# GpSimd builds 8 of the 32 one-hot groups of three tiles in four

## The chip, the cores and the metric

The kernel runs on one core of a Trainium2 chip. The metric is the device time of one launch in microseconds, from runs of the whole program. Engines go by the profile's names: PE is TensorE's matmul, PEld its weight load, DVE is VectorE, ACT is ScalarE, POOL is GpSimd, SP is SyncE.

## The reference

Input x has 8 x 1024 tokens of 128 numbers. Three layers are applied, each to a layer-normed x and added back: a feed-forward layer (times 0.5), a linear-attention layer with running sums, and the same feed-forward layer again. The feed-forward layer is the larger part:

```python
q = (hidden_states @ w_queries.T).reshape(b, t, 2, h, n)
sim = jnp.einsum('btphn,hkpn->pbthk', q, keys)
sx, ix = jax.lax.top_k(sim[0], k)
sy, iy = jax.lax.top_k(sim[1], k)
...
scores, pos = jax.lax.top_k(all_scores, k)
indices = jnp.take_along_axis(all_idx, pos, axis=-1)
de = down_embed[indices]
ue = up_embed[indices]
ew = jnp.einsum('btd,bthkd->bthk', hidden_states, de)
ew = jax.nn.silu(ew) * jax.nn.softmax(scores, axis=-1)
experts_states = jnp.einsum('bthk,bthkd->btd', ew, ue)
mlp = jax.nn.silu(hidden_states @ w_gate.T) * (hidden_states @ w_up.T) @ w_down.T
return mlp + experts_states
```

Each token picks 8 of 2048 experts in each of 4 heads, so 32 picks with a weight each. An expert's number is split into a (16 values) and b (128 values).

## The kernel before

**Tiling.** The 8192 tokens are 64 tiles of 128 tokens; four tiles are a block, so there are 16 blocks in each of the two feed-forward passes ("schedule" with phase 0 and 1), and the attention layer ("mixing") lies between them. The first blocks and the last two of a pass are written out, the ones between run in a hardware loop that holds two blocks.

**No gather.** The kernel computes the down product of every token with all 2048 experts (PE, `experts_down`, L589 to L591), and puts silu of it into `sg` (ACT, `take_down`, L746). The sparse weights come out of a matmul of one-hot matrices: `hot_b` says for each pick which b it has, `vbd` holds for each pick its weight at its a. `gates` (PE, L613) multiplies them into the PSUM tensor `gate`; `weigh` (DVE, L1035) multiplies `gate` into `sg`; `experts_up` (PE, L627) multiplies `sg` by the up table and sums in `acc`.

**The one-hot.** The picks stand transposed: a tile of 128 tokens has 32 groups (GR), each group with 128 picks, one per partition. `hot_b[:, t % 2, g, :]` is 128 numbers per partition: 1.0 where `iota_b` equals the b of that pick. DVE's `one_hot` (L1024) compares all 32 groups of a tile in one instruction of 4096 elements, from `iota_b` and `b_2` (b written twice over, so that pairs of 16-bit numbers are read together). There are two buffers of `hot_b`, so tile t waits for the matmuls of tile t - 2 (semaphore `g_mm`).

**DVE's order in a block n** (four steps t): `one_hot` of tile t + 1 of the same block; at t = 0 also `residual` (L1040) and `statistics` of block n + 2 (L897 to L902); `weigh` of tile t; and `search` of a tile of block n + 1 (top 8 of 128 keys, L915 and L918). At t = 2 the search stands ahead of `weigh`, and at t = 3 `select` (L925 to L966) does. Then `search(n+2, 0)`, `spread(n+1)` (L973 to L1009, which makes `vw` and the transposed b) and `one_hot(n+1, 0)`.

**PE's order in a block**: `gates` 0, `gates` 1, `experts_up` 0, `experts_down` 2, `experts_up` 1, `gates` 2, `experts_down` 3, `turn` (transpose of block n + 2), `experts_up` 2, `gates` 3, then key products, `experts_down` and the mlp of the next blocks, and `experts_up` 3.

**POOL's order in a block**: `deviation(n+2)` (L821, a power of 4 numbers per partition, after `statistics`), `normalise(n+2)` (L827, L830), `low_part(n+2)` (L834, after ACT has copied the turned block) and the mlp product (L870, after ACT's L758). The last block of the first pass (`is_final`) carries three steps of the mixing layer in between, which begin on POOL with L446.

Engines meet only by semaphores, and each engine takes its instructions in the written order. Here are the functions that the diff touches.

Of the kernel before, what the change touches and what calls it, by code (L numbers as in the profile page):

```python
# [26 lines left out]
P = 128  # L27
TPB = 4
# [15 lines left out]
def emit(nc, x, w_qkv_t, w_swiglu_t, w_out_t, w_queries, keys_t, down_t, up, w_gu_t, w_down_t, out):  # L44
# [5 lines left out]
    with ExitStack() as ctx:  # L50
        def sb(name, shape, dt=F32):
            return ctx.enter_context(nc.sbuf_tensor(name, shape, dt))
# [4 lines left out]
        def sem(name):  # L57
            return ctx.enter_context(nc.semaphore(name))
# [45 lines left out]
        ab = sb("ab", [P, 2, TPB * SL], F16)  # L104
# [3 lines left out]
        ab_t = sb("ab_t", [P, 2, TPB * GR], F16)  # L108
# [18 lines left out]
        carrier = sb("carrier", [P, 16])  # L127

# [37 lines left out]
        hot_d = sem("hot_d")  # L166
        g_mm = sem("g_mm")
# [384 lines left out]
        def _(pe):  # L552
# [49 lines left out]
            def gates(n, t):  # L602

                if t < 2:
                    pe.wait_ge(vbd_in if t else vbd0_in, 64 * (n + 1))
                pe.wait_ge(hot_d, 4 * n + t + 1)
                for h in range(2):
                    wait(pe, sg_d, 8 * n + 2 * t + h - 1)
                    for i in range(16):
                        g = 16 * h + i  # L610
                        o = gate[:, h, i // 8, (i % 8) * 64:(i % 8 + 1) * 64]
                        for part in range(2):
                            mm = pe.matmul(o, hot_b[:, t % 2, g, :],  # L613
                                           vbd[:, t, :, g, part, :],
                                           start=(part == 0), stop=(part == 1))
                    mm.then_inc(g_mm, 1)
# [192 lines left out]
        def _(pool):  # L809
# [44 lines left out]
            def body(base, n, cur, nxt, second, odd):  # L854
                if is_final(n, base):
                    mixing_step(mixing, -3)
                if second and not is_lead(n, base):
                    deviation(n + 2)
                if second and not is_lead(n, base):
                    normalise(n + 2, base)  # L860
                if is_final(n, base):
                    mixing_step(mixing, -2)
                if second and not is_lead(n, base):
                    low_part(n + 2, odd)
# [17 lines left out]
        def _(dve):  # L882
# [86 lines left out]
            def spread(n, odd):  # L969
# [8 lines left out]
                dve.tensor_scalar(ab[:, 0, :], picked[:, 0].rearrange(flat), float(NA - 1), None, ALU.min).then_inc(tail_d, 1)  # L978
# [144 lines left out]
```

## Time and profile before

| | |
|---|---|
| median of 3 runs | 1894.53 us (1893.95 to 1898.67) |
| the profiled execution, its own time | 1896.75 us |
| its span, first to last instruction | 1895.0 us |
| PE / PEld busy | 85% / 76% of the span |
| DVE busy | 94% |
| ACT busy | 42% |
| POOL busy | 19% |
| mean granted TensorE clock | 0.963 of full |

"Busy" is the time in which an engine worked on an instruction, over the whole span. The first pass takes about 59 to 806 us, the mixing layer up to about 1105 us, and the second pass goes to the end.

### The profile page before, as it was taken

The numbers are of one execution on the slowest core, as the hardware profiler recorded it, in microseconds if no ns is written. First come the engines' busy times: TensorE is split into PE (matmuls) and PEld (weight loads), VectorE is DVE, ScalarE is ACT, GpSimd is POOL, SyncE is SP. The second block draws the span as 40 slices with busy tenths as digits, with TensorE's granted clock in tenths as the row PEclk, the third lists the DMA queues.
The fourth block names the chain that finished last, engine by engine and source line by source line (L and its number), as shares of the span: only waits on it lengthen the run. The fifth ranks groups of instructions, "written<-read, shape, count | busy, mean of one in ns | idle before, by whom it ended". The sixth has DMA issues, their size and how long they took to land.

```text
span 1895.0 us, 56943 instructions
## 1 busy us (share of the span) xinstructions
PE 1617.4 (85%) x21680; PEld 1439.4 (76%) x21680; DVE 1775.2 (94%) x7092; ACT 794.8 (42%) x1488; POOL 351.0 (19%) x304
## 2 busy tenths in 40 slices
PE   3898888888989899878888588898888888989897
PEld 1787777777878778877888477787777777878787
DVE  6999999999999999968888699999999999999995
ACT  3434433434444443325676244344433444434431
POOL 3111111111110111036565211111111101111100
PEclk8999999999999999999999789999999999999999
DMA  5111111111111000110000011111111110011111
GB/s 156 24 24 24 24 25 24 25 24 25 25 25 24 13 17 21 24 24 1 0 0 1 1 24 29 30 30 30 30 31 30 30 27 15 23 27 30 30 30 35
DMA packets 34120, 48.92 MB, mean 26 GB/s; under 512 B 4528, under 2 KB 14896, under 8 KB 33712
## 3 DMA queue, kind: packets, MB, share of 16 engines
q1 hardware_dynamic: 33840, 45.11, 9.9%
q8 instruction: 186, 3.05, 0.7%
q14 instruction: 94, 0.77, 0.1%
HBM read 7.34 MB, written 4.19 MB: 6 GB/s over the span
## 4 chain that ended last, share of the span: by engine, by line
DVE 73%; issue 14%; PE 8%; ACT 2%; DVEq 1%; POOL 1%; DMA 1%; SPq 0%; ACTq 0%; POOLq 0%
DVE sg L1035 11%; DVE hot_b L1024 10%; DVE idx_y L918 7%; DVE top_y L915 5%; DVE cand_x L915 4%; DVE idx_x L918 4%; DVE pos L937 4%; DVE vw L1009 3%; DVE score L934 2%; DVE hot_a L1001 2%; PE acc L627 2%; PE gate L347 2%; DVE stats L897 1%; DVE half L962 1%; DVE pick L958 1%
## 5 line engine op out<-in xcount | busy, mean ns | idle before, releaser
L627 PE MATMUL acc<-upw,sg 128*128 128x128 f32 x4096 | 483.0, 276 | 33.0 <-DVE sg L1035 33.0
L627 PEld LDWEIGHTS acc<-upw,sg 128*128 128x128 f32 x4096 | 469.5, 193 | 38.5 <-DVE sg L1035 38.4
L746 ACT ACTIVATE sg<-stream 128x512 f32<-128x512 f32 x512 | 304.5, 598 | 328.3 <-PE stream L591 301.5
L613 PE MATMUL gate<-vbd,hot_b 128*128 128x64 f16 x8192 | 287.7, 199 | 123.4 <-DMA vbd<-vw 65.1
L613 PEld LDWEIGHTS gate<-vbd,hot_b 128*128 128x128 f16 x8192 | 277.0, 102 | 145.8 <-issue 51.6
L589 PE MATMUL stream<-xs,down 128*128 128x128 f16 x2048 | 355.6, 220 | 24.3 <-ACT sim L740 23.8
L590 PE MATMUL stream<-xs,down 128*128 128x128 f16 x2048 | 355.2, 220 | 0.0
L591 PE MATMUL stream<-xs,down 128*128 128x128 f16 x2048 | 355.1, 220 | 0.0
L1035 DVE TENSOR_TENSOR sg<-sg,gate 128x1024 f32<-128x1024 f32 x256 | 300.0, 1213 | 28.7 <-PE gate L613 25.8
L1024 DVE TENSOR_TENSOR hot_b<-iota_b,b 128x4096 f16<-128x4096 f16 x128 | 289.1, 2279 | 0.0
L738 ACT COPY cand_x<-stream 128x64 f32<-128x64 f32 x128 | 26.6, 208 | 487.3 <-DVE idx_y L918 342.4
L589 PEld LDWEIGHTS stream<-xs,down 128*128 128x128 f16 x2048 | 201.9, 99 | 37.0 <-ACT sim L740 29.2
L590 PEld LDWEIGHTS stream<-xs,down 128*128 128x128 f16 x2048 | 201.9, 99 | 7.8 <-issue 0.6
L591 PEld LDWEIGHTS stream<-xs,down 128*128 128x128 f16 x2048 | 201.9, 99 | 0.0
L870 POOL TENSOR_TENSOR act_g<-act_g,act_u 128x1024 f32<-128x1024 f32 x32 | 76.4, 2388 | 478.4 <-ACT act_u L758 478.4
L740 ACT COPY sim<-stream 128x512 f32<-128x512 f32 x256 | 140.6, 593 | 1.2 <-PE stream L579 1.2
L918 DVE FIND_INDEX8 idx_y<-top_y,sim 128x8 uint16<-128x128 f32 x512 | 136.5, 285 | 0.0
L834 POOL TENSOR_TENSOR xs<-x_t,xs 128x512 f16<-128x512 f32 x32 | 37.5, 1172 | 520.0 <-ACT x_t L764 520.0
L577 PE MATMUL stream<-keyw,xs 128*128 128x512 f16 x256 | 101.7, 397 | 30.2 <-issue 17.8
L915 DVE MAX8 cand_x<-sim 128x8 f32<-128x128 f32 x512 | 111.1, 279 | 8.5 <-issue 7.2
L915 DVE MAX8 top_y<-sim 128x8 f32<-128x128 f32 x512 | 109.5, 276 | 0.0
L821 POOL TENSOR_TENSOR rstd<-veps,mhalf 128x4 f32<-128x4 f32 x32 | 32.2, 1008 | 380.0 <-DVE veps L902 380.0
(146 smaller groups left out, 2704.3 us busy)
## 6 DMA issues: line engine op xcount, KB each, us to landing
vbd<-vw SPq DMA_DIRECT2D x128, 192.0 KB, 3.8
vbd<-vw SPq DMA_DIRECT2D x128, 64.0 KB, 2.0
out<-x_all SPq DMA_DIRECT2D x16, 256.0 KB, 3.4
sg<-down_t SPq DMA_DIRECT2D x1, 1024.0 KB, 7.4
x_all<-x SPq DMA_DIRECT2D x1, 512.0 KB, 4.3
sg<-w_gu_t SPq DMA_DIRECT2D x1, 256.0 KB, 5.2
w_qkv<-w_qkv_t SPq DMA_DIRECT2D x1, 192.0 KB, 3.6
sg<-w_queries SPq DMA_DIRECT2D x1, 128.0 KB, 4.1
```

What stands on the lines that cost most here:

```text
L577: pe.matmul(o, xs[:, odd, 0, tok], keyw[:, 0, key], start=True, stop=False)
L589: pe.matmul(o, down[:, 0, e], xs[:, odd, 0, tok], start=True, stop=False)
L590: pe.matmul(o, down[:, 0, e], xs[:, odd, 1, tok], start=False, stop=False)
L591: mm = pe.matmul(o, down[:, 1, e], xs[:, odd, 0, tok], start=False, stop=True)
L613: mm = pe.matmul(o, hot_b[:, t % 2, g, :], vbd[:, t, :, g, part, :], start=(part == 0), stop=(part == 1))
L627: mm = pe.matmul(acc[:, t, :], sg[:, t % 2, a, :], upw[:, a, :], start=False, stop=(a == NA - 1))
L740: act.copy(sim[:, t % 2, j * 512:(j + 1) * 512], keys).then_inc(sim_out, 1)
L746: act.activation(sg[:, t % 2, 4 * j:4 * j + 4, :].rearrange("p a t -> p (a t)"), stream[:, bank(f"down {t}", j), :], ACT.Silu).then_inc(dn ...
L915: dve.max(best, keys).then_inc(top_d, 1)
L918: dve.max_index(where, best, among).then_inc(top_d, 1)
L1024: dve.tensor_tensor(by_pair(hot_b[:, t % 2]), by_pair(iota_b[:, None, :].broadcast_to([P, GR, P])), b_2[:, odd, t * GR:(t + 1) * GR, None, ...
L1035: dve.tensor_tensor(s, s, g, ALU.mult).then_inc(sg_d, 1)
```

## The change

The number of groups that DVE compares is GV = 24 in tiles 1, 2 and 3 of a block, and all 32 in tile 0. POOL compares groups 24 to 31 of tiles 1, 2 and 3, with one instruction for each group: 128 elements, `iota_b` against one number per partition. This number has to be 32 bits wide, so b is kept as 32-bit numbers (`b_id`, `b_t`), while a stays 16 bits wide. Ahead of each eight, POOL does a small addition (`begun`), which carries the waits. PE's `gates` of tiles 1 to 3 wait for both engines (`hot_d` and `hot_p`), and DVE's transpose of b waits until POOL is done with the last one.

```diff
+GV = 24
...
-                dve.transpose(ab_t[:, 0, :], ab[:, 0, :]).then_inc(tail_d, 1)
-                dve.transpose(ab_t[:, 1, :], ab[:, 1, :]).then_inc(tail_d, 1)
+                dve.transpose(a_t[:], a_id[:]).then_inc(tail_d, 1)
+                wait(dve, hot_p, 3 * (n - 1) + 3)
+                dve.transpose(b_t[:], b_id[:]).then_inc(tail_d, 1)
...
                 pe.wait_ge(hot_d, 4 * n + t + 1)
+                if t:
+                    pe.wait_ge(hot_p, 3 * n + t)
...
+            def one_hot(n, t):
+
+                wait(pool, g_mm, 8 * n + 2 * t - 2)
+                pool.tensor_tensor(begun[:, t:t + 1], mhalf[:, 0:1], mhalf[:, 0:1], ALU.add)
+                for g in range(GV, GR):
+                    ins = pool.tensor_scalar(hot_b[:, t % 2, g, :], iota_b[:], b_t[:, t * GR + g:t * GR + g + 1], None,
+                                             ALU.is_equal)
+                ins.then_inc(hot_p, 1)
...
-                if second and not is_lead(n, base):
+                if measured:
                     deviation(n + 2)
-                if second and not is_lead(n, base):
+                if cur:
+                    pool.wait_ge(tail_d, at(n, "b_t"))
+                    pool.wait_ge(g_mm, 8 * n + 1)
+                    one_hot(n, 1)
+                    one_hot(n, 2)
+                if measured:
                     normalise(n + 2, base)
                 if is_final(n, base):
                     mixing_step(mixing, -2)
-                if second and not is_lead(n, base):
+                if cur:
+                    pool.wait_ge(sg_d, 8 * n + 3)
+                    one_hot(n, 3)
+                if measured:
                     low_part(n + 2, odd)
...
+                groups = GV if t else GR
                 wait(dve, g_mm, 8 * n + 2 * t - 2)
-                dve.tensor_tensor(by_pair(hot_b[:, t % 2]), by_pair(iota_b[:, None, :].broadcast_to([P, GR, P])),
-                                  b_2[:, odd, t * GR:(t + 1) * GR, None, :].broadcast_to([P, GR, P // 2, 2]),
+                dve.tensor_tensor(by_pair(hot_b[:, t % 2, 0:groups]),
+                                  by_pair(iota_b[:, None, :].broadcast_to([P, groups, P])),
+                                  b_2[:, odd, t * GR:t * GR + groups, None, :].broadcast_to([P, groups, P // 2, 2]),
                                   ALU.is_equal).then_inc(hot_d, 1)
```

POOL's program, one block of the first pass, as it stands before. The names are those of the tensors: `rstd` is `deviation`, `xn` is `normalise`, `xs` is `low_part`, `act_g` is the mlp product.

```order
L821 TENSOR_TENSOR rstd<-veps,mhalf 128x4 [waits stat_d]
L827 TENSOR_TENSOR xn<-x_all,mv 128x512 [waits xt_d]
L830 TENSOR_TENSOR xn<-xn,rstd 128x512 [waits xm0_d,rstd_d]
L834 TENSOR_TENSOR xs<-x_t,xs 128x512 [waits xcp_d]
L870 TENSOR_TENSOR act_g<-act_g,act_u 128x1024 [waits mlp_out]
```

The same place after the change (the line numbers are those of the changed file):

```order
L828 TENSOR_TENSOR rstd<-veps,mhalf 128x4 [waits stat_d]
L842 TENSOR_TENSOR begun<-mhalf 128x1 [waits g_mm,tail_d]
L844 TENSOR_SCALAR hot_b<-iota_b,b_t 128x128 x8
L842 TENSOR_TENSOR begun<-mhalf 128x1 [waits g_mm]
L844 TENSOR_SCALAR hot_b<-iota_b,b_t 128x128 x8
L834 TENSOR_TENSOR xn<-x_all,mv 128x512 [waits xt_d]
L837 TENSOR_TENSOR xn<-xn,rstd 128x512 [waits xm0_d,rstd_d]
L842 TENSOR_TENSOR begun<-mhalf 128x1 [waits g_mm,sg_d]
L844 TENSOR_SCALAR hot_b<-iota_b,b_t 128x128 x8
L850 TENSOR_TENSOR xs<-x_t,xs 128x512 [waits xcp_d]
L895 TENSOR_TENSOR act_g<-act_g,act_u 128x1024 [waits mlp_out]
```

Two runs of eight compares now stand between `deviation` and `normalise`, and one between `normalise` and `low_part`.

In the last block of the first pass, POOL's program after the change reads as follows; before it, the L451, L438, L447 rows (there L446, L433, L442) followed each other with nothing between them.

```order
L451 TENSOR_TENSOR r<-ve,mhalf 128x8 [waits mstat_d]
L842 TENSOR_TENSOR begun<-mhalf 128x1 [waits g_mm,tail_d]
L844 TENSOR_SCALAR hot_b<-iota_b,b_t 128x128 x8
L842 TENSOR_TENSOR begun<-mhalf 128x1 [waits g_mm]
L844 TENSOR_SCALAR hot_b<-iota_b,b_t 128x128 x8
L438 TENSOR_TENSOR sim<-xn,r 128x512 [waits xm_d]
L447 TENSOR_TENSOR x_all<-x_all,xn 128x512
L451 TENSOR_TENSOR r<-ve,mhalf 128x8 [waits z_d,mstat_d]
```

There the compares of tiles 1 and 2 stand behind the mixing layer's power (`r<-ve,mhalf`), which itself waits for DVE's statistics of that layer (`mstat_d`).

## Rows read from the trace of the kernel before

**Rows 1.** The page, busy us, share of the span and instructions of each engine

```profile
PE 1617.4 (85%) x21680; PEld 1439.4 (76%) x21680; DVE 1775.2 (94%) x7092; ACT 794.8 (42%) x1488; POOL 351.0 (19%) x304
```

**Rows 2.** Busy per window: length, PE, PEld, DVE, ACT, POOL, clock, DMA, GB/s

```profile
59.30:806.10 746.80, 661.56 (x9458) 586.68 (x9458) 738.06 (x3100) 303.15 (x559) 94.88 (x71) 0.98 0.10 23
309.00:359.20 50.20, 43.02 (x598) 37.93 (x599) 49.60 (x211) 18.66 (x35) 6.57 (x5) 0.97 0.10 24
```

**Rows 3.** Waits of the whole trace: us in total, times, longest

```profile
DVE sg L1035 <- PE gate L613: 25.8, 4, 8.5
```

**Rows 4.** Groups by shape, DVE's two-input compares and products: busy us, mean ns

```profile
L1024 DVE TENSOR_TENSOR hot_b<-iota_b,b 128x4096 f16<-128x4096 f16 x128 | 289.1, 2279 | 0.0
L1009 DVE TENSOR_TENSOR vw<-hot_a,w 128x1536 f16<-128x1536 f16 x64 | 58.3, 951 | 0.0
L987 DVE STREAM_TRANSPOSE w_t<-wexp 128x128 f32<-128x128 f32 x32 | 10.0, 312 | 1.1
L989 DVE STREAM_TRANSPOSE ab_t<-ab 128x128 f16<-128x128 f16 x32 | 8.6, 269 | 0.0
```

**Rows 5.** Timeline of DVE, one block (start us, duration us, line)

```profile
308.95 4.49 DVE L1024 TENSOR_TENSOR hot_b<-iota_b,b 128x4096 f16<-128x4096 f16 x2
...
315.47 2.35 DVE L1035 TENSOR_TENSOR sg<-sg,gate 128x1024 f32<-128x1024 f32 x2
...
321.10 2.27 DVE L1024 TENSOR_TENSOR hot_b<-iota_b,b 128x4096 f16<-128x4096 f16 x1
...
328.90 2.27 DVE L1024 TENSOR_TENSOR hot_b<-iota_b,b 128x4096 f16<-128x4096 f16 x1
...
334.46 2.33 DVE L1035 TENSOR_TENSOR sg<-sg,gate 128x1024 f32<-128x1024 f32 x2
```

**Rows 6.** Timeline of PE, the same block

```profile
316.99 2.04 PE L613 MATMUL gate<-vbd,hot_b 128*128 128x64 f16 x64 [0.63 <-DMA vbd<-vw]
...
329.72 2.03 PE L613 MATMUL gate<-vbd,hot_b 128*128 128x64 f16 x64
...
336.85 3.84 PE L627 MATMUL acc<-upw,sg 128*128 128x128 f32 x32 [1.52 <-DVE sg L1035]
```

**Rows 7.** Timeline of POOL, the same block

```profile
315.52 1.01 POOL L821 TENSOR_TENSOR rstd<-veps,mhalf 128x4 f32<-128x4 f32 x1 [12.81 <-DVE veps L902]
316.50 1.04 POOL L827 TENSOR_TENSOR xn<-x_all,mv 128x512 f32<-128x512 f32 x1
```

**Rows 8.** Small POOL instructions: two in a row at the start, and a group

```profile
1.13 0.29 POOL L814 TENSOR_SCALAR_AFFINE_SELECT tri<-ones 128x128 f32<-128x128 f32 x1
1.38 0.29 POOL L816 TENSOR_SCALAR_AFFINE_SELECT ident<-ones 128x128 f32<-128x128 f32 x1
...
L439 POOL TENSOR_TENSOR nrq<-rqk,minus 128x4 f32<-128x4 f32 x16 | 3.2, 202 | 1.3
```

**Rows 9.** Timelines of DVE and of POOL at two places where they overlap

```profile
815.35 2.28 DVE L1024 TENSOR_TENSOR hot_b<-iota_b,b 128x4096 f16<-128x4096 f16 x1
...
815.52 3.61 POOL L446 TENSOR_TENSOR r<-ve,mhalf 128x8 f32<-128x8 f32 x1 [15.29 <-DVE ve L484]
...
798.66 1.65 DVE L978 TENSOR_SCALAR ab<-picked 128x128 f16<-128x128 f32 x1
...
797.88 2.35 POOL L870 TENSOR_TENSOR act_g<-act_g,act_u 128x1024 f32<-128x1024 f32 x1 [44.46 <-ACT act_u L758]
```

**Rows 10.** Single lines: durations ns min/median/max, first and last start us

```profile
L978 DVE TENSOR_SCALAR ab<-picked x32: 162/164/1650, 51.2 to 1846.7; 128x128 f16<-128x128 f32 x32
L925 DVE TENSOR_TENSOR pair<-cand_x,top_y x32: 415/795/1084, 37.4 to 1834.0; 128x256 f32<-128x256 f32 x32
L915 DVE MAX8 top_y<-sim x512: 269/276/284, 17.9 to 1829.7; 128x8 f32<-128x128 f32 x171
L1035 DVE TENSOR_TENSOR sg<-sg,gate x256: 1197/1214/1222, 65.1 to 1886.4; 128x1024 f32<-128x1024 f32 x128
```

**Rows 11.** The block at 459 us: timelines of PE and DVE

```profile
482.37 2.03 PE L613 MATMUL gate<-vbd,hot_b 128*128 128x64 f16 x64
...
484.27 2.33 DVE L1035 TENSOR_TENSOR sg<-sg,gate 128x1024 f32<-128x1024 f32 x2
```

**Rows 12.** The first pass's last block: timelines of PE and DVE

```profile
814.20 3.59 PE L613 MATMUL gate<-vbd,hot_b 128*128 128x64 f16 x64 [3.71 <-DMA vbd<-vw]
...
830.90 2.35 DVE L1035 TENSOR_TENSOR sg<-sg,gate 128x1024 f32<-128x1024 f32 x2 [4.80 <-PE gate L613]
```

More of the change, by code:

```diff
@@ L103, in emit @@
         weights = sb("weights", [P, 2, 2, TPB, P])
-        ab = sb("ab", [P, 2, TPB * SL], F16)
+        a_id = sb("a_id", [P, TPB * SL], F16)
+        b_id = sb("b_id", [P, TPB * SL])
         bclamp = sb("bclamp", [P, TPB * SL])
@@ L107, in emit @@
         wsum = sb("wsum", [P, TPB * H])
-        ab_t = sb("ab_t", [P, 2, TPB * GR], F16)
+        a_t = sb("a_t", [P, TPB * GR], F16)
+        b_t = sb("b_t", [P, TPB * GR])
         a_2 = sb("a_2", [P, TPB * GR, 2], F16)
@@ L127, in emit @@
         carrier = sb("carrier", [P, 16])
+        begun = sb("begun", [P, TPB])
         stream = psum("stream", [P, 3, 512])
@@ L166, in emit @@
         hot_d = sem("hot_d")
+        hot_p = sem("hot_p")
         g_mm = sem("g_mm")
@@ L854, in body @@
             def body(base, n, cur, nxt, second, odd):
+                measured = second and not is_lead(n, base)
                 if is_final(n, base):
                     mixing_step(mixing, -3)
-                if second and not is_lead(n, base):
+                if measured:
                     deviation(n + 2)
-                if second and not is_lead(n, base):
+                if cur:
[4 more added lines that the diff above has]
+                if measured:
                     normalise(n + 2, base)
@@ L977, in spread @@
                 dve.wait_ge(tail_d, at(n, "picked"))
-                dve.tensor_scalar(ab[:, 0, :], picked[:, 0].rearrange(flat), float(NA - 1), None, ALU.min).then_inc(tail_d, 1)
+                dve.tensor_scalar(a_id[:], picked[:, 0].rearrange(flat), float(NA - 1), None, ALU.min).then_inc(tail_d, 1)
                 dve.tensor_scalar(bclamp[:], picked[:, 0].rearrange(flat), float(NA), float(P - 1), ALU.is_ge,
@@ L984, in spread @@
                 dve.wait_ge(tail_d, at(n, "bclamp"))
-                dve.tensor_tensor(ab[:, 1, :], bclamp[:], picked[:, 1].rearrange(flat), ALU.max).then_inc(tail_d, 1)
+                dve.tensor_tensor(b_id[:], bclamp[:], picked[:, 1].rearrange(flat), ALU.max).then_inc(tail_d, 1)
                 dve.wait_ge(tail_d, at(n, "b"))
                 dve.transpose(w_t[:], wexp[:].rearrange(flat)).then_inc(tail_d, 1)
-                dve.transpose(ab_t[:, 0, :], ab[:, 0, :]).then_inc(tail_d, 1)
-                dve.transpose(ab_t[:, 1, :], ab[:, 1, :]).then_inc(tail_d, 1)
+                dve.transpose(a_t[:], a_id[:]).then_inc(tail_d, 1)
+                wait(dve, hot_p, 3 * (n - 1) + 3)
+                dve.transpose(b_t[:], b_id[:]).then_inc(tail_d, 1)
                 twice = [P, TPB * GR, 2]
@@ L993, in spread @@
                 dve.wait_ge(tail_d, at(n, "a_t"))
-                dve.tensor_copy(a_2[:], ab_t[:, 0, :, None].broadcast_to(twice)).then_inc(tail_d, 1)
+                dve.tensor_copy(a_2[:], a_t[:, :, None].broadcast_to(twice)).then_inc(tail_d, 1)
                 dve.wait_ge(tail_d, at(n, "b_t"))
-                dve.tensor_copy(b_2[:, odd], ab_t[:, 1, :, None].broadcast_to(twice)).then_inc(tail_d, 1)
+                dve.tensor_copy(b_2[:, odd], b_t[:, :, None].broadcast_to(twice)).then_inc(tail_d, 1)
                 dve.wait_ge(tail_d, at(n, "w_hi"))
```

## The prediction, made before the changed kernel ran

> **What bounds the kernel now.** I read the page first: VectorE is busy 94% of the span, PE 85%, POOL only 19% [rows 1]. An average over stages does not say who sets the pace, so next come the windows. In the first pass DVE is busy 738 of 747 us, and in one block of 50.2 us it is busy 49.6 [rows 2]. The waits confirm it: DVE waited for PE's gates 4 times in the whole program, 25.8 us in all [rows 3]. So a block lasts as long as DVE's own instructions, and work taken off DVE shortens it, as long as nobody else comes late. The single block shows who could: PE has 1.52 us of waiting for DVE ahead of its up matmuls of tile 2 [rows 6], and PE's gates of tile 2 start at 329.72, long before DVE's weigh of tile 2 at 334.46 [rows 5, 6].
>
> **What DVE saves.** The compare of 4096 elements takes 2279 ns. A two-input 16-bit instruction of 1536 elements takes 951 ns [rows 4]. So an element costs (2279 - 951) / 2560 = 0.519 ns, and 1024 elements fewer save 0.53 us; a compare of 3072 should take 1.75 us. That is 3 x 0.53 = 1.59 us in a block. I count 30 of 32 blocks, since in the last block of each pass DVE waits for PE anyway ([rows 12] show one such wait of 4.80 us): 47.8 us.
>
> **What DVE pays.** The transpose of b goes from 16 to 32 bits: 312 against 269 ns [rows 4]. Its copy becomes a cast, which I take at the same 40 ns more. 32 x 0.09 = 2.7 us. The new wait ahead of this transpose costs nothing: POOL's third eight must be done before the gates of tile 3, which DVE's weigh of tile 3 has waited for already. If that cover went, the transposes and with them the whole next block would be late.
>
> **What a POOL compare costs.** The trace has none. The nearest row is a one-input instruction of 128x128: 0.29 us long, and the next starts 0.25 us later [rows 8]. That is the value I take: s = 0.25 us from one to the next. From above: a two-input instruction takes 202 ns for 4 elements [rows 8] and 1.04 us for 512 [rows 7], so about 0.41 us for 128. From below I take 0.15 us, since 4 elements cost 0.20 us even with two inputs, but such instructions start before the one ahead has ended. `begun` costs 0.16 us, from the 202 ns row.
>
> A rule of the Trainium skill is lower: GPSIMD Engine Reference, section 3.1 (Elementwise), gives simple port-bound bodies 1.03 cycles an element at 1.2 GHz, an estimate of 0.11 us for 128 elements before the fixed part. No row here shows it for a compare. With it there is no collision below, and the sum would be that of the first rival.
>
> **Where POOL's work falls.** I set the start of DVE's compare of tile 0 (308.95) to zero [rows 5]. Weigh of tile 0 was at 6.52 and comes to 5.99. POOL's deviation starts 0.05 later, and its next instruction 0.98 after that [rows 7]: 7.02. With `begun` and 8 s, the first eight is done at 7.18 + 2.0 = 9.18, the second at 9.34 + 2.0 = 11.34. The searches beside it are not slowed: MAX8 took 269 to 284 ns in all of 512 places, and weigh 1197 to 1222, though many lay beside POOL's work [rows 10].
>
> PE first. Its gates of tile 1 started at 8.04 [rows 6]; now they wait for the first eight and start at 9.2, that is 1.2 us later. Gates of tile 2 shift as much, from 20.8 to 22.0, their first half done by 23.1; weigh of tile 2, even with all of DVE's gain, starts at 25.5 - 1.6 = 23.9. It holds by 0.8 us. PE's own wait of 1.52 us is eaten by the 1.2. In blocks with less room it does not hold: in the block at 459 us the gates ended at 484.40 and weigh began at 484.27 [rows 11]. I count three or four such blocks at 1 us: 3 us lost.
>
> **The port.** This is the term that decides. [Rows 9] show two-input or widened DVE instructions and POOL's shutting each other out. The power L446 starts 0.17 us after a compare of DVE and lasts 3.61 us. DVE's L978, 164 ns elsewhere, starts under POOL's L870 and lasts 1.65 us [rows 9, 10], until L870 ends. So whoever comes second waits until the first has finished. DVE's compare of tile 2 was at 12.15 and wants to start at 11.62. By then POOL has finished the second eight (11.34) and begun `normalise`, 1.04 us long, to 12.38 [rows 7]. DVE would wait 0.76 us. Before, this `normalise` began at 7.55 after zero, beside weigh and search, and cost nothing. The compare of tile 3 was at 19.95 after zero (328.90 - 308.95, [rows 5]) and comes to about 19.65. It meets nothing: DVE's weigh of tile 1 is half done near 15.2, POOL is through with `normalise` by then, and its third eight ends near 17.5. `normalise` exists in 28 blocks: 28 x 0.76 = 21.3 us lost. Bounds: with s at or below 0.20, `normalise` is over before 11.62 and nothing is lost; with s = 0.41 and the port not given up between the compares, 3.3 us a block.
>
> The Trainium skill has a rule of this kind in SBUF — State Buffer, section "Who interferes with whom": a DVE instruction with two SBUF inputs and a GpSimd one that reads SBUF exclude each other for the whole of the one that came first. The L446 row agrees with it. The Trainium skill's Perfetto Trace Analysis, section "Optimizing Scalar/DVE Operations", draws from it that moving work between these two might not help; by that the gain would be near zero, as in the third rival below.
>
> **A small gain back.** The pair sums L925 take 415 ns alone and 795 at the median, under POOL's `low_part` [rows 10]. PE's turn, and so `low_part`, comes about 1.2 us later, L925 earlier, so they part: 16 x 0.38 = 6 us.
>
> **The last block of the first pass.** There POOL's first eight stands behind the mixing layer's power, which the trace shows from 815.52 to 819.13 [rows 9], about 1.06 us earlier with the two shorter compares ahead of it. The eight is done at 818.1 + 0.2 + 2 = 820.3, and PE's gates of tile 1, at 814.20 before [rows 12], start 6.1 us later. They ran at half clock then (3.59 us), which may give back 1.6 us. DVE's weigh of tile 2 waited 4.80 us for PE, so this is PE's time and shows in the end: 4 us lost, between 0 and 7.
>
> **Sum**: -47.8 + 2.7 + 3 + 21.3 - 6 + 4 = -22.8. Against the profiled execution's 1896.75 us that is 1874 (1.75 of its own time lie outside its span of 1895.0, and the change doesn't touch them). The median shown is 2.2 lower, which would give 1871.7. I say 1872.5, and count the rivals from the same middle, 1895.5.
>
> **The rivals.** 0.3% (5.7 us) is about what a measurement of this kernel tells from no change.
>
> *The port costs nothing.* The compares are quicker (s up to 0.20), or DVE slips in between two of POOL's instructions and `normalise` waits for it. For it: DVE asks first in that case, and the wait is one s at most. Against it: at 0.25 `normalise` stands ready just before DVE. Then the 21.3 falls away: 1895.5 - 44 = 1851.5. Chance 0.27.
>
> *POOL keeps the port, and the compares are slower: slower than before.* POOL's instructions in a row overlap (the one after L821 starts 0.03 us before it ends, [rows 7]), so a waiting DVE may not get in before the eight and the first half of `normalise` are over, at 8.38 + 16 s. The loss a block is 16 s - 3.24, and it eats the other 44 us (47.8 - 2.7 - 3 + 6 - 4) when it is 44 / 28 = 1.57 us, at s = 0.30. At s = 0.35 it is 2.36 a block: 66 - 44 = 22 slower, 1917; at 0.41 it is 3.3, and 1944. For it: 0.30 is well inside my bounds. Against: no row shows a waiting engine passed over. Chance 0.20.
>
> *No effect*, the same with s near 0.30: 1890 to 1900. Chance 0.08. PE as the bound alone needs s above 0.35 and stays within this case or the slower one.
>
> *Forecast*: the port costs part of the gain, 1862 to 1888. Chance 0.45.
>
> So faster 0.72, same 0.08, slower 0.20. The range goes from 1850, the clean case, to 1905; the far end of the slow case stays out.
>
> **What would show it.** DVE's 3072-element compare at 1.75 us; those of tile 2, and only those, at 2.5 us, with POOL's L834 beside them. POOL's L844 some 0.25 us apart. PE's gates of tile 1 released by POOL 9.2 us into a block. L925 back at 0.42. Gates in the last block of the first pass near 821. I am wrong if tile 2's compare is clean in all blocks, or if it ends only with POOL's whole row of instructions, or if weigh of tile 2 waits for PE.

## The result, and the profile after

The changed kernel took 2000.09 us (median of 4 runs, 1997.54 to 2003.44) against 1894.69 us before: ratio 1.0553, 95% interval 1.0531 to 1.0575. It is 105 us slower where I had forecast 22 us faster, and outside my range. Its span is 1999.0 us.

The page after, busy us, share of the span and instructions; it answers to [rows 1]:

```profile
PE 1655.0 (83%) x21680; PEld 1484.7 (74%) x21680; DVE 1758.3 (88%) x7092; ACT 803.9 (40%) x1488; POOL 903.2 (45%) x1168
```

DVE is busy 17 us less while the span grew by 104: the loss is waiting. POOL (GpSimd) has 552 us more work, and 471 of it are the compares, as the groups by shape say (busy us, mean ns of one, idle time before and what ended it; they answer to [rows 4] and [rows 8]):

```profile
L844 POOL TENSOR_SCALAR hot_b<-iota_b,b_t 128x128 f16<-128x128 f16 x768 | 471.2, 631 | 0.0
L1051 DVE TENSOR_TENSOR hot_b<-iota_b,b 128x3072 f16<-128x3072 f16 x96 | 171.4, 1786 | 0.0
```

768 compares of 0.25 us would have been 192. What follows from it shows in one block. Its time zero, the start of DVE's first compare, is 325.32. POOL's timeline there (start us, us), which answers to [rows 7]:

```profile
331.35 1.04 POOL L828 TENSOR_TENSOR rstd<-veps,mhalf 128x4 f32<-128x4 f32 x1 [11.89 <-DVE veps L927]
332.36 0.19 POOL L842 TENSOR_TENSOR begun<-mhalf 128x1 f32<-128x1 f32 x1
332.54 4.68 POOL L844 TENSOR_SCALAR hot_b<-iota_b,b_t 128x128 f16<-128x128 f16 x8
337.19 0.20 POOL L842 TENSOR_TENSOR begun<-mhalf 128x1 f32<-128x1 f32 x1
337.35 6.22 POOL L844 TENSOR_SCALAR hot_b<-iota_b,b_t 128x128 f16<-128x128 f16 x8
343.54 1.04 POOL L834 TENSOR_TENSOR xn<-x_all,mv 128x512 f32<-128x512 f32 x1
...
369.79 2.36 POOL L895 TENSOR_TENSOR act_g<-act_g,act_u 128x1024 f32<-128x1024 f32 x1 [10.75 <-ACT act_u L765]
```

And the timelines of PE and DVE in the same block, which answer to [rows 5] and [rows 6]:

```profile
337.35 3.45 PE L620 MATMUL gate<-vbd,hot_b 128*128 128x64 f16 x64 [6.17 <-POOL hot_b L844]
...
337.30 1.75 DVE L1051 TENSOR_TENSOR hot_b<-iota_b,b 128x3072 f16<-128x3072 f16 x1
339.27 1.22 DVE L1063 TENSOR_TENSOR sg<-sg,gate 128x1024 f32<-128x1024 f32 x1 [0.23 <-PE gate L620]
340.84 1.22 DVE L1063 TENSOR_TENSOR sg<-sg,gate 128x1024 f32<-128x1024 f32 x1 [0.34 <-PE gate L620]
...
352.62 2.35 DVE L1063 TENSOR_TENSOR sg<-sg,gate 128x1024 f32<-128x1024 f32 x2 [1.89 <-PE gate L620]
...
371.00 1.23 DVE L1003 TENSOR_SCALAR a_id<-picked 128x128 f16<-128x128 f32 x1
```

The first eight starts where the prediction put it, 7.22 after zero, but takes 4.68 us instead of 2.0. PE idles for 6.17 us, released by POOL; its gates of tile 1 start at 12.03, not at 8.04 or 9.2, and take 3.45 us, not 2.04. DVE waits for them twice, and 1.89 us more at tile 2. At the end `a_id` (the first instruction that writes a, L978 before) takes 1.23 us, since it begins under POOL's mlp product. The windows of the block, of PE's idle time and of the gates (columns as in [rows 2]):

```profile
325.30:378.00 52.70, 42.82 (x606) 38.02 (x603) 49.27 (x210) 19.35 (x36) 24.09 (x32) 0.94 0.10 23
331.30:337.40 6.10, 0.05 (x2) 0.06 (x3) 5.68 (x29) 0.00 (x0) 6.05 (x12) 0.69 0.02 5
337.40:340.90 3.50, 3.50 (x66) 3.50 (x67) 2.93 (x3) 1.19 (x3) 3.50 (x4) 0.56 0.00 0
```

PE did nothing for 6 us, and in the 3.5 us after that its granted clock is 0.56, most of it at 1.2 GHz, the lower of its two levels. So the lateness costs twice in this block: 4 us of start, and 1.4 us of length. The waits of the whole trace (us, times, longest), which answer to [rows 3]:

```profile
PE gate L620 <- POOL hot_b L844: 171.8, 32, 12.7
DVE sg L1063 <- PE gate L620: 143.9, 90, 9.0
```

DVE's waits for PE went from 25.8 us and 4 places to 143.9 and 90. Single lines (ns min/median/max), which answer to [rows 10]:

```profile
L1003 DVE TENSOR_SCALAR a_id<-picked x32: 163/1218/1242, 51.2 to 1946.8; 128x128 f16<-128x128 f32 x32
L1051 DVE TENSOR_TENSOR hot_b<-iota_b,b x128: 1741/1754/2289, 59.2 to 1970.0; 128x3072 f16<-128x3072 f16 x96, 128x4096 f16<-128x4096 f16 x32
L842 POOL TENSOR_TENSOR begun<-mhalf x96: 187/392/1762, 65.7 to 1969.8; 128x1 f32<-128x1 f32 x96
L844 POOL TENSOR_SCALAR hot_b<-iota_b,b_t x768: 595/600/2282, 65.8 to 1975.6; 128x128 f16<-128x128 f16 x192
```

**The account** of DVE, span against span (+104): waits of weigh for PE +118 (25.8 to 143.9); `a_id` +26 (3.3 to 29.5 over the undisturbed 0.164 us; it is disturbed in 28 of 32 blocks); compares -45 (289.1 to 244.5); pair sums (L925 before, L950 after, and the line behind each) -8; weigh itself +4 (mean 1213 to 1218 ns); `b_id` +2 (284 to 348 ns); `hot_a` +2 (1218 to 1288 ns). That makes +99, and some 5 us are not assigned. By place, the blocks of the two passes grew by 45.6 and 44.6 us. From the start of the first pass's last block to the first compare of the second pass, which takes in the mixing layer, it is 298.8 to 309.4: +10.6. The second pass's last block has the remaining 3.3.

### The profile page after: what moved, and what is told of

It reads as the page before. It is cut to its first block, busy times and chain, and to the rows that moved or that the text cites. A ratio compares the mean times of both kernels' runs of the same rounds, so it can differ in the third digit from the quotient of the medians.

```text
span 1999.0 us, 58071 instructions
## 1 busy us (share of the span) xinstructions
PE 1655.0 (83%) x21680; PEld 1484.7 (74%) x21680; DVE 1758.3 (88%) x7092; ACT 803.9 (40%) x1488; POOL 903.2 (45%) x1168
## 4 chain that ended last, share of the span: by engine, by line
issue 44%; POOL 27%; PE 15%; DVE 9%; ACT 3%; DMA 0%; POOLq 0%; DVEq 0%; SPq 0%; ACTq 0%
POOL hot_b L844 17%; PE acc L634 5%; POOL begun L842 4%; PE gate L620 3%; POOL act_g L895 2%; PE gate L352 2%; POOL xs L850 1%; POOL xn L834 1%; PE stream L594 1%; PE stream L596 1%; PE stream L595 1%; DVE ssq L494 1%; DVE sim L510 1%; POOL rqk L442 1%; DVE sg L1063 1%
## 5 line engine op out<-in xcount | busy, mean ns | idle before, releaser
L620 PE MATMUL gate<-vbd,hot_b 128*128 128x64 f16 x8192 | 317.1, 207 | 234.4 <-POOL hot_b L844 171.8
L620 PEld LDWEIGHTS gate<-vbd,hot_b 128*128 128x128 f16 x8192 | 307.2, 107 | 255.7 <-issue 224.2
L634 PEld LDWEIGHTS acc<-upw,sg 128*128 128x128 f32 x4096 | 477.8, 195 | 1.2 <-DVE sg L1063 1.2
L844 POOL TENSOR_SCALAR hot_b<-iota_b,b_t 128x128 f16<-128x128 f16 x768 | 471.2, 631 | 0.0
L1063 DVE TENSOR_TENSOR sg<-sg,gate 128x1024 f32<-128x1024 f32 x256 | 303.6, 1218 | 147.4 <-PE gate L620 143.9
L895 POOL TENSOR_TENSOR act_g<-act_g,act_u 128x1024 f32<-128x1024 f32 x32 | 76.8, 2401 | 376.4 <-ACT act_u L765 376.4
L1051 DVE TENSOR_TENSOR hot_b<-iota_b,b 128x3072 f16<-128x3072 f16 (+1 forms) x128 | 241.9, 1911 | 0.0
```

Source lines behind the costliest of these rows:

```text
L620: mm = pe.matmul(o, hot_b[:, t % 2, g, :], vbd[:, t, :, g, part, :], start=(part == 0), stop=(part == 1))
L634: mm = pe.matmul(acc[:, t, :], sg[:, t % 2, a, :], upw[:, a, :], start=False, stop=(a == NA - 1))
L844: ins = pool.tensor_scalar(hot_b[:, t % 2, g, :], iota_b[:], b_t[:, t * GR + g:t * GR + g + 1], None, ALU.is_equal)
L895: pool.tensor_tensor(g, g, act_u[:].rearrange("p c t -> p (c t)"), ALU.mult).then_inc(mlp_d, 1)
L1051: dve.tensor_tensor(by_pair(hot_b[:, t % 2, 0:groups]), by_pair(iota_b[:, None, :].broadcast_to([P, groups, P])), b_2[:, odd, t * GR:t * G ...
L1063: dve.tensor_tensor(s, s, g, ALU.mult).then_inc(sg_d, 1)
```

## The experiments

Each is cut from the changed kernel unless it says otherwise. Ratios are to the kernel before on the same chip, where it took 1894.7 to 1897.3 us, with 95% intervals. Two readings serve for all: at what time after a block's zero the gates of tile 1 start, and how long they last (means over the 26 middle blocks). These and the two last columns come from the one execution whose trace was kept; for e_best that is the slowest of its five, 1859.26 us.

| kernel | median us | ratio | start | length | us per block at 1.2 GHz | DVE waits for gates, us |
|---|---|---|---|---|---|---|
| before | 1894.7 | 1 | 8.14 | 2.44 | 1.8 | 25.8 |
| e_gain | 1846.08 | 0.9734 | 7.95 | 2.33 | 2.2 | 28.2 |
| e_port | 1890.18 | 0.9964 | 8.04 | 2.47 | 2.2 | 24.9 |
| e_t23 | 1869.33 | 0.9861 | 8.10 | 2.37 | 2.1 | 24.9 |
| e_t316 | 1852.85 | 0.9761 | 8.22 | 2.39 | 2.2 | 32.0 |
| e_best | 1844.59 | 0.9724 | 8.37 | 2.55 | 2.9 | 34.4 |
| e_best2 | 1849.1 | 0.9761 | 8.46 | 2.38 | 2.6 | 39.5 |
| e_early | 1881.75 | 0.9926 | 9.09 | 2.56 | 2.9 | 40.8 |
| e_cheap | 1885.51 | 0.9937 | 9.36 | 2.57 | 3.4 | 41.0 |
| e_gv28 | 1934.07 | 1.0190 | 10.0 | 3.14 | 5.5 | 46.7 |
| e_warm | 1943.21 | 1.0258 | 11.95 | 2.04 | 1.8 | 92.6 |
| e_split | 1986.12 | 1.0481 | 12.03 | 3.49 | 7.1 | 136.0 |
| after | 2000.09 | 1.0553 | 12.05 | 3.49 | 7.5 | 143.9 |

**e_gain: DVE's part alone.** DVE compares 24 groups; nobody does the other eight, which stay zero, so the weights of those picks are left out.

```diff
-                if t:
-                    pe.wait_ge(hot_p, 3 * n + t)
...
-                if cur:
-                    pool.wait_ge(tail_d, at(n, "b_t"))
-                    pool.wait_ge(g_mm, 8 * n + 1)
-                    one_hot(n, 1)
-                    one_hot(n, 2)
...
```

> VectorE compares 24 groups in tiles 1 to 3 and nobody compares the other 8 (left out of the computation: they stay zero), GpSimd does none of the new work and PE waits only for VectorE. Both theories expect what the prediction gave for this term, 3 x 0.53 us in 30 blocks less 3 us for the 32-bit b: about 45 us faster than before, near 1850 us. If it is much less, the gain itself was mis-sized.

Measured 1846.08 us (1843.29 to 1846.51), 0.9734 [0.9718, 0.975]: 50 us faster. A compare of 3072 elements takes 1.744 us, by the groups of this kernel:

```profile
L1041 DVE TENSOR_TENSOR hot_b<-iota_b,b 128x3072 f16<-128x3072 f16 x96 | 167.4, 1744 | 0.0
```

DVE's compares take 48.6 us less here, as forecast; the pair sums take 8 us less, and `b_id`, `a_id` and the waits take back some 6. So the gain was sized right, and all of the loss came with POOL's part.

**e_port: POOL's work without its use.** DVE compares all 32 groups, POOL writes its eights to a spare tensor, and PE does not wait for them.

```diff
-                if t:
-                    pe.wait_ge(hot_p, 3 * n + t)
...
+                wait(pool, hot_p, 3 * (n - 1) + t)
...
-                    ins = pool.tensor_scalar(hot_b[:, t % 2, g, :], iota_b[:], b_t[:, t * GR + g:t * GR + g + 1], None,
+                    ins = pool.tensor_scalar(spare_b[:, t, g - GV, :], iota_b[:], b_t[:, t * GR + g:t * GR + g + 1], None,
...
-                groups = GV if t else GR
+                groups = GR
```

> VectorE compares all 32 groups as before, GpSimd does its 24 compares a block at the same places into a spare tile that nobody reads, and PE doesn't wait for GpSimd. Theory A (GpSimd's compares are too slow, so PE's gates of tile 1 start late and VectorE then waits for PE): nearly no cost, 1895 to 1910 us. Theory B (the shared way into SBUF makes VectorE's two-input and widened instructions wait): most of the loss stays, 1950 us or more.

Measured 1890.18 us (1888.96 to 1890.78), 0.9964 [0.995, 0.9978]. DVE's compare beside POOL's, by the groups of this kernel:

```profile
L844 POOL TENSOR_SCALAR spare_b<-iota_b,b_t 128x128 f16<-128x128 f16 x768 | 472.0, 632 | 0.0
L1051 DVE TENSOR_TENSOR hot_b<-iota_b,b 128x4096 f16<-128x4096 f16 x128 | 289.7, 2284 | 0.0
```

POOL does the same 472 us of compares, and DVE's mean is 2284 ns, as before (2279). So this row of POOL instructions costs DVE's compares nothing, and the 105 us appear only where PE waits for POOL's result. The kernel is even 7 us faster than before, and below the 1895 to 1910 us that I expected: the pair sums take 8 us less (L950 420 ns at the median, before 795), since POOL is still in its third eight when they run, and `low_part` comes after them. `a_id` is disturbed in 2 blocks alone.

**e_t23: only tiles 2 and 3.** These have 13 us and more between POOL's start and PE's need.

```diff
-                if t:
-                    pe.wait_ge(hot_p, 3 * n + t)
+                if t > 1:
+                    pe.wait_ge(hot_p, 2 * n + t - 1)
...
-                    one_hot(n, 1)
...
-                groups = GV if t else GR
+                groups = GV if t > 1 else GR
```

> GpSimd compares 8 groups only in tiles 2 and 3; VectorE does all 32 of tile 1 again, so PE's gates of tile 1 wait for nobody new. Theory A: the loss is gone and two thirds of the gain is left, 1862 to 1880 us. Theory B: the collisions at VectorE's compares of tiles 2 and 3 and in the spread are still there, so it is slower than before, 1930 us or more.

Measured 1869.33 us (1867.14 to 1872.4), 0.9861 [0.9845, 0.9878]: 26 us faster. Without POOL's part in tile 1 all of the loss is gone. The gates start at 8.10, as before.

**e_probe: the price of a compare alone**, cut from the kernel before. At the end of the second pass POOL does rows of three instructions each: this compare at 32, 128 and 512 elements, at 512 in 16 and in 32 bits, an addition of a constant, and a subtraction of two tensors.

```diff
+            for k in range(3):
+                pool.tensor_scalar(pr_h[:, 0, k, 0:P], iota_b[:], pr_s[:, 0:1], None, ALU.is_equal)
...
+                pool.tensor_scalar(pr_h[:, 3, k, 0:P // 4], iota_b[:, 0:P // 4], pr_s[:, 0:1], None, ALU.is_equal)
...
+                pool.tensor_tensor(pr_h[:, 4, k, 0:P], iota_b[:], iota_b[:], ALU.subtract)
```

> The kernel before, with small GpSimd instructions in rows of three after all else: compare of 128 elements 16-bit and 32-bit against a number per partition, 16-bit against a constant, 16-bit add of a constant, 16-bit compare of 32 elements, compares of 512 elements in both widths, and a two-input 16-bit subtraction. If the 0.58 us is the 16-bit form, the 32-bit one takes 0.3; if it is the number per partition, the constant takes 0.3; if it is the comparison, the add takes 0.3. If none of these, the slope from 32 to 512 elements tells how much is fixed.

The single lines of this kernel (ns min/median/max):

```profile
L889 POOL TENSOR_SCALAR pr_h<-iota_b,pr_s x3: 596/650/657, 1845.9 to 1847.1; 128x128 f16<-128x128 f16 x3
L897 POOL TENSOR_SCALAR pr_h<-iota_b,pr_s x3: 355/355/359, 1858.8 to 1859.4; 128x32 f16<-128x32 f16 x3
L899 POOL TENSOR_SCALAR pr_h<-act_h,pr_s x3: 1557/2946/3626, 1859.8 to 1864.9; 128x512 f16<-128x512 f16 x3
L901 POOL TENSOR_SCALAR pr_f<-xn,pr_s x3: 1557/1557/1557, 1867.8 to 1870.9; 128x512 f32<-128x512 f32 x3
```

and its groups by shape:

```profile
L895 POOL TENSOR_SCALAR pr_h<-iota_b 128x128 f16<-128x128 f16 x3 | 1.5, 525 | 0.0
L903 POOL TENSOR_TENSOR pr_h<-iota_b 128x128 f16<-128x128 f16 x3 | 1.1, 396 | 0.0
```

The shortest of each, 355, 596 and 1557 ns for 32, 128 and 512 elements, lie on a line of 2.5 ns an element and 0.27 us. At 512 elements the 16-bit and the 32-bit form have the same shortest time, so the 16 bits are not the price. A two-input subtraction of the same 128 costs 396, less than this one-input compare. The addition of a constant (L895) has neither a compare nor a number per partition and takes 525 ns already, so most of the price is there without these two. What makes it stays open. The compare with a constant, and the 32-bit one of 128 elements, lay partly under DVE's instructions and give no undisturbed time. The one run of this kernel took 1894.92 us.

**e_cheap: a quicker instruction in its place.** It selects by position, not by `b_t`, so the eights hold no true picks.

```diff
-                    ins = pool.tensor_scalar(hot_b[:, t % 2, g, :], iota_b[:], b_t[:, t * GR + g:t * GR + g + 1], None,
-                                             ALU.is_equal)
+                    ins = pool.affine_select(out=hot_b[:, t % 2, g, :], in_=iota_b[:], compare_op=ALU.is_equal, fill=0.0, base=-g,
+                                             pattern=[[1, P]], channel_multiplier=0)
```

> The changed kernel in all its order and waits, but each of GpSimd's compares against a number per partition is replaced by an affine select of the same 128 elements (so these 8 groups hold another pattern than the one-hot; that part of the computation is wrong in value). It is the instruction whose 0.25 us the prediction took as the price. If only the price of the compare was wrong (theory A), this gives the prediction's sum: 1850 to 1875 us, gates of tile 1 near 9.3 us after the block's first compare. If the order and the waits themselves are what costs, it stays above 1930 us.

Measured 1885.51 us (1882.84 to 1886.09), 0.9937 [0.9921, 0.9954]. This is the kernel that I had predicted, with s = 0.25 true; I expected 1850 to 1875 us, and it missed that by 10. POOL's timeline in one block (zero is 307.6) has the times of the prediction, 7.18 for the first eight and 11.34 for `normalise`, within 0.2 us:

```profile
314.78 2.02 POOL L844 TENSOR_SCALAR_AFFINE_SELECT hot_b<-iota_b 128x128 f16<-128x128 f16 x8
...
318.87 1.06 POOL L834 TENSOR_TENSOR xn<-x_all,mv 128x512 f32<-128x512 f32 x1
320.07 2.37 POOL L837 TENSOR_TENSOR xn<-xn,rstd 128x512 f32<-128x512 f32 x1
```

and its groups give the price:

```profile
L844 POOL TENSOR_SCALAR_AFFINE_SELECT hot_b<-iota_b 128x128 f16<-128x128 f16 x768 | 197.1, 305 | 0.0
```

Taking away the price alone gives back 115 us of 2000. Against the 1872.5 of my sum 13 us are left. What the trace shows beyond the sum is `a_id` under POOL's mlp product (15.8 us over the undisturbed time, before 3.3), the waits of weigh for PE (+15 us, where I had 3) and the last block with the mixing layer (306.9 against 298.8, where I had 4; part of it is in these waits). The port went the other way, cheaper than forecast: DVE's compare of tile 2 had a mean of 2181 ns, 0.43 over 1.75, not 0.76.

**e_early: POOL's first eight ahead of its deviation**, and of the mixing layer's power, as soon as DVE's compare of tile 1 is over.

```diff
+                if cur:
+                    pool.wait_ge(tail_d, at(n, "b_t"))
+                    pool.wait_ge(hot_d, 4 * n + 2)
+                    one_hot(n, 1)
...
-                    pool.wait_ge(tail_d, at(n, "b_t"))
-                    pool.wait_ge(g_mm, 8 * n + 1)
-                    one_hot(n, 1)
```

> The changed kernel, but GpSimd compares tile 1 ahead of the deviation (and in the first pass's last block ahead of the mixing layer's step), as soon as VectorE's compare of tile 1 is over. Eight compares from 3.9 us are done at 8.8, where PE's gates of tile 1 stood at 8.0 to 8.2. Theory A: almost all of the loss is gone, 1850 to 1872 us, and the mixing stage is back near 298 us. If lateness at tile 1 is not the cause it stays near 2000.

Measured 1881.75 us (1875.17 to 1884.72), 0.9926 [0.9909, 0.9942]: 118 us faster than the change, with compares no cheaper (mean 713 ns against 631). They start 3 us earlier and PE's gates at 9.09. I expected 1850 to 1872 us, so it missed by 10: `a_id` is still disturbed in 22 blocks (15.9 us), and the stretch with the mixing layer is at 302.8, not back near 298.

**e_gv28: four groups instead of eight** in each of the three tiles.

```diff
-GV = 24
+GV = 28
```

> GV = 28: GpSimd compares 4 groups of tiles 1 to 3 at the places of the change. The first four are done at 7.2 + 4 x 0.58 = 9.5 us, 1.4 us after PE's old start; VectorE saves 0.8 us a block. Theory A with room: PE's 1.4 us are within the 1.5 us that PE had waited, so 1865 to 1885 us. If the cost is in proportion to the number of compares, half of the loss stays: 1945 us.

Measured 1934.07 us (1925.33 to 1936.75), 1.019 [1.0158, 1.0222]. I missed this one: I expected 1865 to 1885 us. The gates start only 1.9 us late, and they last 3.14 us already, where they lasted 2.44. But weigh's waits for PE are only 21 us longer than before. DVE itself is busy 1781.8 us, 7 more than before, though it compares less:

```profile
L1051 DVE TENSOR_TENSOR hot_b<-iota_b,b 128x3584 f16<-128x3584 f16 x96 | 199.9, 2083 | 0.0
L1003 DVE TENSOR_SCALAR a_id<-picked x32: 163/1225/1240, 51.1 to 1882.4; 128x128 f16<-128x128 f32 x32
```

`a_id` loses 25 us more than before, as much as in the change. The compare of tile 2 meets `normalise`, with a mean of 2224 and at most 2975 ns where tiles 1 and 3 have 2019 and 2006: 7 us. Together that is more than the 22 us that DVE's shorter compares save.

**e_warm: is it the clock?** 64 matmuls without use run on PE ahead of the late gates; their results are overwritten. The wait for a free gate buffer moves ahead of them.

```diff
+                if t == 1:
+                    pe.wait_ge(sg_d, 8 * n + 1)
+                    for i in range(64):
+                        pe.matmul(gate[:, 0, 0, 0:64], keyw[:, 0, 0:P], keyw[:, 0, P:P + 64], start=True, stop=True)
...
```

> The changed kernel, plus 64 small 16-bit matmuls on PE ahead of the gates of tile 1, written to a part of the gate tensor that the gates then overwrite: PE works where it had waited some 6 us for GpSimd. GpSimd's lateness is the same. If the granted clock of TensorE is a part of the loss (the gates of tile 1 took 3.5 us there and 2.4 us before), they take about 2.0 us again and the kernel gains 1 to 1.5 us a block: 1955 to 1975 us. If only the lateness counts, it stays at 2000 us.

Measured 1943.21 us (1941.51 to 1948.56), 1.0258 [1.024, 1.0277]: 57 us faster with 2048 matmuls more, and more than the 1955 to 1975 us that I expected. The matmuls without use (L614) and the gates of tile 1 in a block whose zero is 314.4, and the windows of the stretch between them and of the gates:

```profile
322.07 2.04 PE L614 MATMUL gate<-keyw 128*128 128x64 f16 x64 [0.15 <-DVE sg L1068]
326.37 2.04 PE L625 MATMUL gate<-vbd,hot_b 128*128 128x64 f16 x64 [2.26 <-POOL hot_b L849]
```

```profile
324.10:326.40 2.30, 0.04 (x2) 0.03 (x2) 2.26 (x21) 0.00 (x0) 2.30 (x5) 1.00 0.00 0
326.40:328.50 2.10, 2.10 (x66) 2.10 (x67) 2.10 (x3) 1.19 (x3) 2.10 (x2) 1.00 0.00 0
```

PE still idles for 2.26 us ahead of the gates, where it had idled for 6.17, but the granted clock is 1.00 in both stretches, and the gates take 2.04 us again, though they start as late (11.95). DVE's waits fall from 143.9 to 92.6. `a_id` loses as much as in the change. So of the 105 us about 57 are the clock, a little more than half, and 48 the late start with all else.

**e_split: is it the mlp product?** POOL does it in 8 pieces, so that `a_id` can slip in.

```diff
-                    pool.tensor_tensor(g, g, act_u[:].rearrange("p c t -> p (c t)"), ALU.mult).then_inc(mlp_d, 1)
+                    for c in range(8):
+                        part = slice(c * P, (c + 1) * P)
+                        ins = pool.tensor_tensor(g[:, part], g[:, part], u[:, part], ALU.mult)
```

> The changed kernel, with GpSimd's mlp product (2.4 us in one instruction) cut into 8 instructions of 128 elements, so that VectorE can take the way into SBUF between two of them. Its first widened instruction of the spread waited 1.06 us in 28 of 32 blocks. If that is on the path, 1970 to 1985 us; if it is hidden by other waits, 2000 us.

Measured 1986.12 us (1984.14 to 1988.98), 1.0481 [1.0464, 1.0499]: 14 us faster, a little less than the 1970 to 1985 us that I expected. The single line of `a_id`, and the groups of the two-input instructions behind it:

```profile
L1007 DVE TENSOR_SCALAR a_id<-picked x32: 161/164/165, 49.9 to 1931.2; 128x128 f16<-128x128 f32 x32
L1011 DVE TENSOR_TENSOR wexp<-wexp,wsum 128x128 f32<-128x128 f32 x32 | 16.7, 523 | 0.0
L1014 DVE TENSOR_TENSOR b_id<-bclamp,picked 128x128 f32<-128x128 f32 x32 | 16.5, 517 | 0.0
```

No `a_id` waits any more (165 ns at most, 1242 in the change). But the instructions behind it now wait for the pieces in its place: `bclamp` goes from 214 to 453 ns, `wexp` from 280 to 523 and `b_id` from 348 to 517, 21 us in all. So 29.5 us go, 21 come back, and with the waits for PE 8 us shorter the kernel gains 14.

**Versions with the share where the slack is: e_t316, e_best, e_best2.** e_t316 gives POOL nothing, 0, 8 and 16 groups in tiles 0 to 3. e_best takes e_early's place in the order and 4, 8 and 16 groups in tiles 1 to 3; e_best2 takes 4, 10 and 18.

```diff
+CUT = [GR, 28, 24, 16]
...
-                for g in range(GV, GR):
+                for g in range(CUT[t], GR):
...
-                groups = GV if t else GR
+                groups = CUT[t]
```

> Tile 1 whole on VectorE, 8 groups of tile 2 and 16 groups of tile 3 on GpSimd, whose 16 compares (9.3 us, and 1.75 under VectorE's compare) from about 16 us end at 27, ahead of PE's gates of tile 3 at 31. Theory A: as much gain for VectorE as the change meant to have, 1848 to 1860 us. If GpSimd's share as such costs, slower than the run with 8 and 8 (1869).

> GpSimd's share by the time that it has: 4 groups of tile 1, ahead of the deviation (3.9 to 6.4 us after the block's first compare, before PE's gates at 8), 8 of tile 2 and 16 of tile 3. VectorE saves 28 x 0.066 = 1.86 us a block. 1840 to 1850 us by the theory of lateness; above 1853 if tile 1 costs anything at all.

> As the run with 4, 8 and 16 groups, but 4, 10 and 18. VectorE saves 32 x 0.066 = 2.1 us a block; GpSimd's last eighteen end near 29.5 us, PE's gates of tile 3 stand at 30.5. 1835 to 1848 us if there is still room, slower than the run with 16 if GpSimd is late at tile 3.

Measured: e_t316 1852.85 us (1848.56 to 1854.98), 0.9761 [0.9744, 0.9777]; e_best 1844.59 us (1842.3 to 1859.26), 0.9724 [0.9707, 0.974]; e_best2 1849.1 us (1847.92 to 1854.06), 0.9761 [0.9744, 0.9778]. All three beat the kernel before; e_best is some 50 us faster than it and 155 faster than the change, with 896 compares on POOL where the change has 768. Its groups (in the trace of its slowest execution):

```profile
L845 POOL TENSOR_SCALAR hot_b<-iota_b,b_t 128x128 f16<-128x128 f16 x896 | 607.8, 698 | 0.2 <-issue 0.2
```

It goes as fast as e_gain, in which nobody does the eights. But it takes 28 groups off DVE where e_gain takes 24, which by 0.066 us a group should be worth some 8 us more, so POOL's work is hidden but for some 6 us. e_best2, with two groups more in tiles 2 and 3, is 5 to 7 us slower than e_best and just misses the 1835 to 1848 us that I expected. In the block read, its last eighteen still end before PE's gates of tile 3 (at 330.45 against 330.70 us), so why it is slower stays open.

## Why the prediction was wrong

**What DVE saves: right.** Forecast 47.8; the compares of e_gain take 48.6 us less, the compare of 3072 takes 1.75 us, and weigh was hardly slowed (1218 ns, before 1213). **What DVE pays: too high.** The 32-bit transpose takes 270 ns, not 312, and the cast 288, where the copy took 286, so the 2.7 us are near nothing. What did grow is `b_id`, from 284 to 348 ns (2 us); as it took 285 ns in e_port, the 32 bits are not the reason, and that one stays open.

**What a POOL compare costs: the step that failed.** I took s = 0.25 us from one to the next, by an AFFINE_SELECT of 128x128, with 0.41 as the upper bound by a two-input instruction. The compares come 0.58 us apart, and one is 596 ns long undisturbed. The upper bound was right for what it was read from, as a two-input subtraction of 128 takes 396 ns; the step that failed is that a one-input instruction would take less. I had written that PE becomes the bound only with s above 0.35, and worked out nothing for it; with 0.58 it is late in every block, by some 4 us. The Trainium skill's rule of 1.03 cycles an element (GPSIMD Engine Reference, section 3.1) does not hold for this compare either: by it 128 elements would be an estimated 0.11 us and a fixed part, and the slope of the probe is 2.5 ns an element, 0.32 us for 128. With an instruction of the price that I had assumed, in e_cheap, the kernel is some 12 us faster than the one before on the same chip, not 105 slower.

**Where POOL's work falls: right in its working, wrong in its input, and one effect missing.** The rule "first eight done at 7.18 + 8 s" gives 11.8 with s = 0.58, and the gates that it releases were measured to start at 12.05. My sign of it came too: weigh of tile 2 waits for PE, 1.89 us in the block shown. But I treated PE's lateness as time alone, to be paid out of its 1.52 us of waiting. In this kernel an idle PE also loses its clock: the gates of tile 1 lasted 3.49 us instead of 2.44, and 7.5 us of a block ran at 1.2 GHz instead of 1.8. e_warm puts 57 us on that. [Rows 12] had shown it already (3.59 us for 64 matmuls after 3.71 us of idle), and I used it only to subtract from a loss. The table shows how it grows: the gates last 2.56 and 2.57 us where they start at 9.1 and 9.4, and 3.14 where they start at 10.0.

**The port: right that there is one, wrong about who pays.** DVE's compare of tile 2, which I had at 2.5 us, is clean in all blocks, which was one of my signs of being wrong: its longest is 1793 ns. That of tile 3, which was to meet nothing, met the late `normalise`, at a mean of 1853 and at most 2254. Together that is 4 us of the trace (171.4 less 96 x 1.744). POOL's instructions waited instead, up to 2282 ns for a compare of 596 and 1762 for a `begun`, in the middle of a row whose next one was always ready. So whoever is in an instruction finishes it, and then the other gets in, even against a full queue. That agrees with the Trainium skill's rule that the two exclude each other for the whole of the first instruction (SBUF — State Buffer, "Who interferes with whom"). What a DVE instruction can lose is the rest of one POOL instruction: `a_id` goes from 164 to 1218 ns under the 2.36 us mlp product. DVE's compares lost nothing to the 472 us of short ones in e_port, but where the short ones meet a row of short DVE instructions, as in e_split, several of these lose 0.2 us each. The slower rival, in which POOL keeps the port through a whole eight, is refuted: its sign came true, its mechanism didn't. The forecast's collision with `normalise` is real where the timing is met: in e_cheap, at 0.43 us in place of 0.76, and in e_gv28.

**A term that was missing: `a_id`.** Before, it ran just behind POOL's mlp product (undisturbed in all but a few blocks), with 0.33 us to spare. In the block of [rows 5 to 7]:

```profile
350.56 2.35 POOL L870 TENSOR_TENSOR act_g<-act_g,act_u 128x1024 f32<-128x1024 f32 x1 [13.29 <-ACT act_u L758]
...
353.24 0.16 DVE L978 TENSOR_SCALAR ab<-picked 128x128 f16<-128x128 f32 x1
```

In the block of the change shown above, the product, which waits for PE's work, comes 2.9 us later after zero, and `a_id` only 1.4. So it falls under the product, as in 28 of 32 blocks: 26 us in all. I had the pair of rows [rows 9, 10] in hand, and used it for the port's rule and not for that line itself.

**Pair sums: right in size**, they are at 0.42 us in all 32 places (8 us, forecast 6). The reason that I gave, PE's turn coming later, isn't needed: they are at 0.42 in e_port too, where PE is not late. **The last block of the first pass: right in kind, too small**, by s again. PE and POOL there (zero is 851.6):

```profile
868.73 3.57 PE L620 MATMUL gate<-vbd,hot_b 128*128 128x64 f16 x64 [12.68 <-POOL hot_b L844]
...
863.79 4.68 POOL L844 TENSOR_SCALAR hot_b<-iota_b,b_t 128x128 f16<-128x128 f16 x8
```

The eight ends 16.9 us after zero and the gates start at 17.1, 9.0 later than before, where I had 6.1. They last 3.57 us, before 3.59, so the 1.6 us that I thought might come back did not. The block and the mixing layer grew by 10.6 us; the forecast was 4, at most 7.

**The rivals.** "The port costs nothing" was nearly true of DVE's compares and still not the outcome. The versions that do not make PE late come near its 1851.5: e_t316 with 1852.85 us, e_best with 1844.59. None of the rivals was worked out with PE late in every block, and I left the far end of the slow case out of the range.

## What to carry to other kernels

Before work moves to another engine, time that very instruction (opcode, operands, type) on it: here a neighbour of another opcode was off by 2.3 times, and the bound from a two-input instruction didn't hold. Then ask of each moved piece when its first reader needs it, and give the new engine only what is done by then: 24 groups a block on POOL made the kernel 5.5% slower, 28 in other places 2.8% faster. Count an idle PE twice, since here the matmuls behind the gap ran slower too. And when an engine becomes late, look at every pair of instructions that had just missed each other.

## What the runs showed of the hardware

- POOL's 16-bit compare of 128 elements with a number per partition costs 596 ns, at 2.5 ns an element and 0.27 us fixed; a subtraction of two tensors of that size costs 396 and an AFFINE_SELECT 305.
- Its price is not in the 16 bits (1557 ns at 512 elements in both widths), and mostly not in the compare or the number per partition (an addition of a constant takes 525).
- DVE gets in between two POOL instructions of a full queue: its compares take 2284 ns beside 472 us of POOL's, 2279 without. One POOL instruction of 2.36 us holds a 164 ns instruction up to 1218 ns; cut in 8, it holds the three instructions behind that one up by about 0.2 us each instead (e_split).
- A start of PE that comes 1.9 us late already makes 64 small matmuls last 3.14 us instead of 2.44, and 3.9 us late 3.49; 64 matmuls without use ahead of them gave 57 us of 2000 back.
